# Softmax scaling moved from VectorE to GpSimd, and the scores' factor moved into the query copies, in one attention stage

### What does this kernel compute?

```python
def attention(x, Wq, Wk, Wv, Wo):        # 16 heads of 16 channels, 4 groups of keys and values
    ...
    scores = jnp.einsum('bghsd,bgtd->bghst', Q, K) / jnp.sqrt(jnp.float32(D_K))
    mask = jnp.triu(jnp.full((S, S), -1000000000.0, dtype=scores.dtype), k=1)
    attn = jax.nn.softmax(scores + mask, axis=-1)
    out = jnp.einsum('bghst,bgtd->bghsd', attn, V)
    ...
    return out @ Wo
...
h = x + attention(rms_norm(x, norm1_w), Wq, Wk, Wv, Wo)
h = h + moe(rms_norm(h, norm2_w), router_w, router_b, W1, b1, W2, b2, W3, b3)
```

### Which lines change?

VectorE in stage "la" now only takes the reciprocals of the sums; GpSimd multiplies them into the probabilities, as its first instruction of a step. The factor of the scores (0.25) is multiplied into the query copies, as the second operation of an instruction that is there already; the exponentials then run with scale 1.0, and the separate multiplication of the maxima by the factor is gone in this stage. The self-attention stage "sa" stays as it was.

```diff
-            "la": signals({**inner_counts, **each(TILES, "shifted squared summed_up row_hi row_lo")}),
+            "la": signals({**inner_counts, **each(TILES, "shifted squared summed_up row_hi row_lo inverted")}),
...
-                        last = act.activation(p, p if st == "la" else S[:, o:o + SEQ], ACT.Exp, scale=scale,
+                        last = act.activation(p, p if st == "la" else S[:, o:o + SEQ], ACT.Exp, scale=1.0 if st == "la" else scale,
...
+                def scale_probs(i, s):
+                    hold(pool, g["inverted"], i + 1)
+                    p = probs[:, s * 2048:s * 2048 + 1024].rearrange("p (n k) -> p n k", k=SEQ)
+                    pool.tensor_tensor(p, p, rsum[:, s * HEADS:(s + 1) * HEADS].unsqueeze(2).broadcast_to([P, HEADS, SEQ]), ALU.mult)\
+                        .then_inc(g["p_scaled"].sem, 1)
+
                 for k in range(INNER_STEPS):
+                    if live(k, 2, TILES) and st == "la":
+                        scale_probs(k - 2, k % 2)
...
-                            chain.mark(dve.tensor_scalar(out[:, :, :, par, :], q, mask, None, ALU.mult))
+                            chain.mark(dve.tensor_scalar(out[:, :, :, par, :], q, mask, scale, ALU.mult, ALU.mult))
...
-                        chain.link(dve.tensor_reduce(m, p.rearrange("p (n k) -> p n k", k=SEQ), AX.X, ALU.max, negate=True))
+                        dve.tensor_reduce(m, p.rearrange("p (n k) -> p n k", k=SEQ), AX.X, ALU.max, negate=True)\
+                           .then_inc(g["maxima"].sem, 1)
                     else:
...
-                    dve.tensor_scalar(m, m, scale, None, ALU.mult).then_inc(g["maxima"].sem, 1)
+                        dve.tensor_scalar(m, m, scale, None, ALU.mult).then_inc(g["maxima"].sem, 1)
 
                 def scale_probs(i, s):
                     hold(dve, g["exped"], i + 1)
                     r = rsum[:, s * HEADS:(s + 1) * HEADS]
+                    if st == "la":
+                        hold(dve, g["p_scaled"], i - 1)
+                        dve.reciprocal(r, ssum[:, s * HEADS:(s + 1) * HEADS]).then_inc(g["inverted"].sem, 1)
+                        return
                     chain.link(dve.reciprocal(r, ssum[:, s * HEADS:(s + 1) * HEADS]))
```

### What does the profiler show before the change?

How to read it: one execution, slowest core, us unless ns; L and a number is a source line. 1 busy time by engine, 2 the same in 40 slices (tenths; PEclk the granted TensorE clock), 3 DMA queues, 4 the chain that set the end, 5 groups by cost and what they waited for, 6 DMA issues and landing times.

```text
span 911.3 us, 22535 instructions
## 1 busy us (share of the span) xinstructions
PE 794.5 (87%) x7777; PEld 586.4 (64%) x7777; DVE 532.9 (58%) x1449; ACT 428.8 (47%) x1495; POOL 467.2 (51%) x673
## 2 busy tenths in 40 slices
PE   5898978799988988899998868787689999999996
PEld 4676756688866435677776657676565665665664
DVE  4676858568763444678887576699453342332332
ACT  2777757345552432566667112587412333333322
POOL 6675645365656874987774268556744112111112
PEclk9999989999998999999999999999889999999999
DMA  6137452364555132665545520424373375156112
GB/s 216 54 120 227 137 154 61 146 180 124 165 152 173 47 92 70 183 183 157 163 109 154 195 83 1 140 70 119 94 249 109 82 246 173 25 164 173 19 13 24
DMA packets 65613, 115.00 MB, mean 126 GB/s; under 512 B 6368, under 2 KB 22496, under 8 KB 64992
## 3 DMA queue, kind: packets, MB, share of 16 engines
q1 hardware_dynamic: 59120, 106.29, 37.6%
q0 software_dynamic: 4080, 5.15, 3.4%
q10 hardware_dynamic: 2304, 2.13, 0.9%
HBM read 78.99 MB, written 34.55 MB: 125 GB/s over the span
## 4 chain that ended last, share of the span: by engine, by line
PE 59%; DVE 16%; ACT 10%; issue 6%; POOL 4%; DMA 3%; SPq 1%; POOLq 0%; DVEq 0%; another core or an unknown queue 0%; ACTq 0%
ACT probs L1333 6%; PE ps L997 6%; PE ps L678 5%; PE ps L1158 5%; PE ps L1160 4%; PE ps L1159 4%; PE ps L694 3%; DVE probs L1861 2%; PE ps L556 2%; PE ps L1182 2%; PE ps L718 2%; PE ps L1170 2%; PE ps L1184 2%; PE ps L1183 2%; PE ps L576 2%
## 5 line engine op out<-in xcount | busy, mean ns | idle before, releaser
L1759 POOL DMA_INDIRECT out_x<-vbuf,kbuf x23 | 35.9, 1560 | 176.0 <-ACT vbuf L1450 170.1
L1526 POOL TENSOR_TENSOR piece_out<-piece_in,piece_out 128x512 f16<-128x512 f32 x96 | 114.7, 1195 | 7.7
L2334 DVE TENSOR_TENSOR probs<-ps,ctx_t 128x512 f32<-128x512 f32 x46 | 29.6, 686 | 127.2 <-PE ps L1160 127.2
L678 PE MATMUL ps<-pack_const,probs 128*128 128x128 f32 x512 | 75.2, 279 | 5.4 <-issue 3.1
L1525 POOL CAST piece_out<-piece_in 128x512 f16<-128x512 f32 x96 | 61.2, 637 | 34.5 <-DMA w_parts<-piece_out 33.9
L678 PEld LDWEIGHTS ps<-pack_const,probs 128*128 128x128 f32 x512 | 57.6, 142 | 22.1 <-issue 15.8
L1158 PE MATMUL ps<-arena,qbuf 128*128 x184 | 70.0, 380 | 1.3 <-ACT qbuf L1443 1.3
L556 PE MATMUL ps<-ones 128*128 128x256 f16 x455 | 61.0, 292 | 10.2 <-DMA pack_const<-in_const 9.6
L1159 PE MATMUL ps<-arena,qbuf 128*128 x184 | 69.7, 379 | 0.0
L1160 PE MATMUL ps<-arena,qbuf 128*128 x184 | 69.7, 379 | 0.0
L1274 ACT ACTIVATE probs<-probs,mx 128x256 f32<-128x256 f32 x128 | 63.1, 498 | 7.3 <-DVE mx L1861 7.3
(11 more groups left out here) (321 smaller groups left out, 2168.8 us busy)
## 6 DMA issues: line engine op xcount, KB each, us to landing
piece_in<-in_w SPq DMA_DIRECT2D x96, 256.0 KB, 3.0
w_parts<-piece_out SPq DMA_DIRECT2D x96, 256.0 KB, 3.3
arena<-w_parts SPq DMA_DIRECT2D x8, 3072.0 KB, 12.7
ctx_t<-in_ctx SPq DMA_DIRECT2D x32, 256.0 KB, 3.0
x_rows<-arena SPq DMA_DIRECT2D x1, 2990.0 KB, 11.4
qbuf<-x_rows ACTq DMA_DIRECT2D x16, 130.0 KB, 2.5
arena<-in_ffn SPq DMA_DIRECT2D x1, 2068.0 KB, 9.4
mask_i<-in_mask SPq DMA_DIRECT2D x32, 64.0 KB, 2.8
```

The source lines that it names most:

```text
L678: last = pe.transpose(AB[:, o:o + P], pr[:, 2 * c + n, kt * P:(kt + 1) * P], ident)
L1526: pool.tensor_tensor(both[:, PIECE:], src, both[:, 0:PIECE], ALU.subtract).then_inc(piece_split, 1)
```

### What were the times without the change?

| | before |
|---|---|
| median of 3 runs | 916.59 us (915.09 to 918.97) |
| profiled execution: its time | 913.25 us |
| profiled execution: its span | 911.3 us |
| busy: PE | 794.5 us (87%) |
| busy: DVE (VectorE) | 532.9 us (58%) |
| busy: ACT (ScalarE) | 428.8 us (47%) |
| busy: POOL (GpSimd) | 467.2 us (51%) |
| stage "la" in the trace | about 572 to 660 us |
| busy from 608 to 626 us (18 us) | PE 14.68, DVE 17.13, ACT 15.22, POOL 12.24 us |

### Did it help?

Run time went up by 0.72%.

| | before | after |
|---|---|---|
| median | 914.93 us (16 runs) | 922.33 us (16 runs) |
| lowest to highest | 908.87 to 918.97 us | 916.83 to 927.61 us |
| ratio to before | | 1.0072, 95% interval 1.0054 to 1.0090 |
| profiled execution: time, span | 913.25, 911.3 us | 921.45, 919.0 us |
| DVE / POOL busy | 532.9 / 467.2 us | 522.7 / 478.6 us |

The change makes the kernel 0.7% slower, 7.4 us between the medians. The range on record, 920 to 937 us, holds the time; the point, 928, is too high: it was 11.4 us above the 916.59 us of the first three runs, and 7.4 us were measured.

A forecast was written before the change was run, and what follows sets the result against it. It took a GpSimd circle of 10.8 us a tile, against 9.1 before, to bound the stage. About 1 us each for the first two scalings plus 8.5 to 10 made 11 to 12 on 916.6: 928 us, range 920 to 937.

The forecast's parts named there:

- Slower, since the scaling stays on the path and closes a circle with the root and the pieces: Stage "la": GpSimd's scaling, still awaited by the turning, starts only when the previous tile's pieces are done; slower, chance 0.89.
- The factor rides for nothing in the query copies: Query copies of stage "la": multiplying the score factor in there adds no time.
- VectorE is relieved of 1.85 us a tile: VectorE in stage "la": loses the scaling, 1.495 us, and the factor on the maxima, 0.359 us, for 8 tiles.
- A circle of 10.8 us: GpSimd's round per tile: scaling 2.3, turning 1.09, copy and square 1.44, root to last piece 5.74, handing over 0.2; before 9.1.
- 1.7 us each for five to six tiles, 11 to 12 us in all: Later tiles of the stage: 1.7 us each, 8.5 to 10 us; with the first two scalings 11 to 12 us.
- The first scaling about 1 us more, the second, which meets the first root and its pieces, about 1: Start of the stage: first scaling, on idle GpSimd, about 1 us dearer than on VectorE; second loses about 1 us.
- The pieces always set the scaling's start: GpSimd in the stage: the scaling starts when the weight pieces are done, not when VectorE's inverses are ready.
- A lower clock while TensorE waits, for the upper part of the range: TensorE: a lower clock while it waits, one of two reasons given for the upper part of 920 to 937 us.
- The circle that only VectorE and TensorE close, 0.8 us longer, for the lower part of the range: Stage's round through VectorE and TensorE only: 0.8 us longer, not 1.7, giving the lower part of 920 to 937 us.
- The strongest way to 905 us, with the pieces done in time: Counter-case: pieces end in time, scaling hides behind ScalarE's exponentials, VectorE saves 1.85 us for most tiles; about 905 us, faster 0.06.

### Why was the prediction right, and which of its terms were too large?

The main cause: GpSimd runs its part of a step in a fixed order, scaling, then the root of the tile before, then two weight pieces, and the root has to wait until the scaled probabilities have been turned on TensorE and copied by ScalarE, which squares for the root only behind that copy. So the scaling of the next tile waits for the pieces of this step, and a steady tile takes a round of 10.07 us where TensorE runs at full clock, where it took 9.10 us before (in the profiled execution of the change, partly at a low clock, the four rounds from the third turning on took 11.18, 10.07, 11.17 and 10.00 us). With the pieces ahead of the root, the same instructions on the same engine took 915.03 us against 914.98 before (ratio 1.0007, interval 0.9987 to 1.0027); with the change as it was, 922.33 against 914.93 us, the ratio is 1.0072 (1.0054 to 1.0090).

Point by point, with each step of the prediction in short:

- "Slower, since the scaling stays on the path and closes a circle with the root and the pieces": right. With the scaling alone moved, the chain ran scaling, turning, copy, square, root, pieces, scaling, at 10.07 us, four times in a row.
- "The factor rides for nothing in the query copies": borne out as far as it can be measured. The factor alone gave a ratio of 0.9994 (0.9961 to 1.0027), and a query copy took 479 ns with it and 476 without.
- "VectorE is relieved of 1.85 us a tile": it is, by 10.2 us of busy time in all (532.9 to 522.7), somewhat less than 8 times 1.85 since another VectorE instruction, the norm, got longer (1,066 ns for 576 in the mean). In the steady rounds at full clock none of it could shorten the time, since the circle that sets the pace no longer runs through VectorE.
- "A circle of 10.8 us": the term that was mis-sized. In the kernel with the scaling alone moved, it took 2.14 us from the scaling's start to the turning's start (618.21 to 620.35), where the sum had 2.3 and 0.2; the instruction itself took 1.90 to 2.08 us and not 2.3. From the turning's start to the root it took 2.25 us (610.28 to 612.53), where the sum had 1.09 and 1.44: ScalarE copies the first half while the second is being turned, so the two may not be added. Root to last piece took 5.68 us against 5.74. Together 10.07, 0.7 us less than forecast.
- "1.7 us each for five to six tiles, 11 to 12 us in all": too large for that reason. With matmuls of no use added in TensorE's waits, all at full clock up to 644 us, the rounds took 10.07, 10.06, 10.07 and 10.00 us against 8.87, 9.12, 9.11 and 7.31 before, and the round after them won 1.1 us back (8.08 against 9.15). There the stage got 6.6 us longer; measured were 7.4 us between the medians.
- "The first scaling about 1 us more, the second, which meets the first root and its pieces, about 1": too large, and a tile early. In the change itself the first turning came 0.5 us later (12.62 us behind the projection of tile 1, 12.12 before). The second scaling met no pieces: it waited 3.35 us for the reciprocal, and its round was not longer (8.83 against 9.04 us). The third was the first to come straight from the pieces, and its round took 9.43 us against 8.53.
- "The pieces always set the scaling's start": in the profiled execution two steady tiles waited for VectorE's reciprocal instead, behind projections at the low clock (3.73 us for 2.00). There the stage got 9.5 us longer.
- "A lower clock while TensorE waits, for the upper part of the range": it came: 0.84 of full speed from 626 to 644 us and 0.68 from 644 to 660 us, where it was 1.00 and 0.85 before. But filling TensorE's waits with matmuls of no use brought the clock back to 1.00 up to 644 us and left the time at 921.51 us, ratio 1.0088 (1.0056 to 1.0120). It is not the main cause; a microsecond or two from it is not excluded, since the two medians differ by 0.8 us and the added matmuls cost something too. Over the whole execution the mean granted clock (median of the runs) was 0.968 with the change, 0.975 before and 0.973 with the added matmuls, but also 0.970 with the factor alone, at 914.88 us. That the longer waits bring it down is not shown: with the scaling alone moved TensorE waited in every round as well, at a clock of 1.00 from 590 to 644 us.
- "The circle that only VectorE and TensorE close, 0.8 us longer, for the lower part of the range": not borne out. With the pieces ahead of the root the steady rounds took 8.81 us, 0.30 less than the 9.11 before. The 0.8 compared GpSimd with VectorE's mean of 1.495 us, but in two steady rounds before, VectorE's scaling took 2.04 us, behind a subtraction on GpSimd; GpSimd's own takes 1.90 to 2.08.
- "The strongest way to 905 us, with the pieces done in time": even with the pieces out of the way the time was only that of before. GpSimd's scaling and its hand-overs take most of what VectorE's shorter program gives: of 1.85 us a tile, 0.30 us arrived in the steady rounds. In the one trace of it, even that was lost ahead of them: the first turning came 14.27 us behind the projection of tile 1, 12.12 before. Part of this delay is not the scaling's, as that execution met a clock of 0.91 from 572 to 590 us, where it was 1.00 before; with the pieces behind the root, at a clock of 1.00, it was 12.62 us.

### What carries over to other kernels?

Before work is moved to an engine that is half idle, write down that engine's order in one step and ask which of its instructions waits for the result of the moved one: if one does, all that stands behind it up to the next round joins the path, however little the engine is busy on average. The order of independent work on that engine, here weight pieces ahead of a wait or behind it, can be worth more (7 us here) than the placement itself. And in a sum of a chain, take pieces from start to start, not by durations: halves that are pipelined between engines overlap.

### What did the runs show of the hardware beyond that?

VectorE and GpSimd held each other up in these traces when VectorE's instruction reads two inputs from the on-chip buffer. With the pieces ahead of the root, VectorE's norm of a tile (two such inputs, 128x256) started 0.11 us behind GpSimd's scaling and ended 0.28 us behind its end, after 2.07 us; before, five of the eight took 0.47 or 0.48 us, with a mean of 576 ns over all. Timeline of both engines in that kernel:

```profile
615.57 0.36 DVE L2035 TENSOR_TENSOR xn_all<-ps,xn_all 128x256 f32<-128x256 f32 x1
615.74 1.90 POOL L1620 TENSOR_TENSOR probs<-probs,rsum 128x1024 f32<-128x1024 f32 x1 [1.05 <-DVE rsum L2010]
615.85 2.07 DVE L2041 SCALAR_TENSOR_TENSOR xn<-xn_all,rstd,arena 128x256 f32<-128x256 f32 x1
```

The first row, which has one input in the matmul accumulator, took 0.36 us, about half of it beside the scaling; no delay is to be seen in it. The other way round it showed before the change: a 128x512 subtraction on GpSimd that takes 1.16 us took 2.24 us when VectorE's scaling started at the same moment.

```profile
612.77 1.22 DVE L1998 TENSOR_TENSOR probs<-probs,rsum 128x1024 f32<-128x1024 f32 x1
612.77 2.24 POOL L1526 TENSOR_TENSOR piece_out<-piece_in,piece_out 128x512 f16<-128x512 f32 x1
```

The Trainium skill, "SBUF — State Buffer", section "SBUF: two separate sides", describes this as an exclusive lock on a pair of ports, taken by a VectorE operation with two SBUF inputs (against a GpSimd operation that reads SBUF) or by a GpSimd operation, whichever starts first, for the whole instruction. The two timelines agree in the main: the one held up ended behind the other, by 0.28 and 1.02 us, though somewhat sooner than its own time alone (0.47 and 1.16 us) would have it.

GpSimd's scaling was dearer than VectorE's by less than expected: 1.90 us against a mean of 1.495 us, VectorE's own being 1.22 us where nothing disturbed it and 2.04 us where it began beside a subtraction on GpSimd (621.22 to 622.38), as in this row of the kernel before:

```profile
621.41 2.04 DVE L1998 TENSOR_TENSOR probs<-probs,rsum 128x1024 f32<-128x1024 f32 x1
```

The Trainium skill, "GPSIMD Engine Reference", section "Elementwise — side-by-side cycle accounting", has 4,497 ns for an f32 addition of two tiles of 2,048 columns on GpSimd, 1.96 times VectorE's; half of that, 2.25 us, would be an estimate for this size from that page. The trace has 1.90 us, with one operand of 16 columns read 64 times each, and 1.55 times VectorE's undisturbed 1.22 us.
